# Row gathers that also wait for the Gram matrices of the tile before last, and both Gram halves of a tile in one run

## The chip, the cores and the metric

The kernel runs on one core of a Trainium2 chip. The metric is the device time of one execution in microseconds (us). Before the change it is 433.67 us, the median of three runs (431.08, 433.67, 434.4). The profile is one further execution with the hardware profiler on.

## What is computed

2048 samples have 27 feature vectors of 128 numbers each: one dense vector (`r_bottom_output`) and 26 rows looked up in tables by `ids`. For each sample the kernel forms the 27x27 Gram matrix of its features, takes the 351 products above the diagonal, appends the dense vector, and runs a three-layer network.

```python
all_emb = jnp.concatenate([bottom_output[:, None, :], embeddings], axis=1)
gram = jnp.einsum('bfd,bgd->bfg', all_emb, all_emb)
z = gram[:, _TRIU_I, _TRIU_J]
h = jnp.concatenate([z, r_bottom_output], axis=1)
h = jnp.maximum(h @ W_top1 + b_top1, 0.0)     # 479 -> 512
h = jnp.maximum(h @ W_top2 + b_top2, 0.0)     # 512 -> 256
y = h @ W_top3                                # 256 -> 1
```

## The kernel before

The samples are cut into 16 tiles of 128. Two tiles make a pair (index `i`, 8 pairs; the tile in the pair is `p`, 0 or 1, so tile number 2i+p), and two pairs make a wide group of 512 samples (index `q`, 4 groups).

A tile's features reach the transposed array `embT` in two ways. Eight features come from tables of 1000 rows and are *looked up by matrix product*: VectorE (DVE) builds one-hot matrices from the ids (`build_onehot`, L479), TensorE (PE) multiplies them with the tables (`look_up`, L358), ScalarE (ACT) copies the result out of PSUM (L553) and places it (`place_lookups`, L560). The other 18 features are *gathered*: GpSimd (POOL) issues one indirect DMA per feature (`gather`, L335) that brings 128 rows into the row buffer `rows[p]`. There are two row buffers, so tile t uses the buffer that tile t-2 used. The 18 gathers fall into six groups. PE transposes a group (`turn`, L370) when its gathers have landed, and DVE copies it into `embT` (L225).

When `embT` holds all 27 features of a tile, PE computes its Gram matrices (`grams`, L384): 128 small products, in two halves of 64 samples with a PSUM tile each. The profile counts 128 matmul instructions for each half. ACT copies the halves out (`move_gram`, L215), the SP queue packs them into `z` by DMA (`pack`, L296), and PE runs the network on a pair (`mlp`, L416 to L436) with ACT's activations (L596, L604).

All engines run programs written out by hand, and are tied by semaphores only. POOL's program is a plain row of gathers, tile after tile. Before the 18 gathers of tile 2i+p, from tile 2 on, it waits for two things (L328, L329): the six groups of tile 2i+p-2 are transposed (`group_turned`), and DVE has copied this tile's ids (`ids_staged`). DVE makes that copy (`stage_ids`, L470) at fixed places of its own program.

PE's program alternates two phases for a pair i. In `look_up_phase(i)` it computes the Gram matrices of tile 2i-1, does eight half look-ups, and transposes tile 2i. In `mlp(i-1)` it runs the network for the pair before, computes the Gram matrices of tile 2i and transposes tile 2i+1. In both, the first Gram half, the first transposed group, a step of the phase and the second Gram half follow each other; where k is 0 in the look-up phase, the Gram half stands ahead of the look-up step instead of behind it. At the start, PE does the look-ups of the whole first wide group, the transposes of tiles 0 and 1, and then the Gram matrices of tile 0, before the first look-up phase.

Of the kernel before, what the change touches and what calls it, by code (L numbers as in the profile page):

```python
# [1 line left out]

# [48 lines left out]
HALVES = 2  # L75
# [21 lines left out]
def tower(nc, bottomT, ids, ids_looked, tables, W1, b1, W2, b2, W3, out):  # L97
# [18 lines left out]
    with ExitStack() as ctx:  # L116
# [3 lines left out]
        def sem(name):  # L120
            return ctx.enter_context(nc.semaphore(name))
# [58 lines left out]
        gram_done = sem("gram_done")  # L180
# [19 lines left out]
        def halves_of(k):  # L200

            return [(n, half) for n in range(SET * k, SET * (k + 1)) for half in range(2)]
# [25 lines left out]
        def pack_last(engine, queue):  # L228

            engine.wait_ge(h1_done, M1 * LAST)  # L230
            engine.wait_ge(last_moved, 2 * HALVES)
            for f, g, row, n in LAST_PACKS[queue]:
                engine.dma_start(z[row:row + n, :, P:PAIR], gram[g:g + n, f:f + CHUNKS, P:PAIR]  # L233
                                 ).then_inc(last_packed[queue], 16)
# [78 lines left out]
        @block.gpsimd  # L313
        def _(pool):
            pool.memset(identity[:], 0.0).then_inc(identity_zero, 1)
            pool.wait_ge(identity_zero, 1)
            pool.affine_select(out=identity[:], in_=identity[:], compare_op=ALU.not_equal, fill=1.0, base=0,
                               pattern=[[-1, P]], channel_multiplier=1).then_inc(identity_ready, 1)


            pool.iota(row_number_i[:], pattern=[[VROWS, VCHUNKS]], base=0, channel_multiplier=1).then_inc(numbers_made, 1)

            pool.memset(w1[:, 0:CHUNKS, :], 0.0).then_inc(w1_zero, 1)


            def gather(i, p, first):
                if not first:
                    pool.wait_ge(group_turned, NG * (2 * i + p - 1))  # L328
                    pool.wait_ge(ids_staged, 2 * i + p - 1)  # L329
                else:  # L330
                    pool.wait_ge(first_ids_loaded[p], 16)
                pool.sem_inc(tile_begun, 1)
                for g, features in enumerate(GROUPS):
                    for f in features:
                        pool.indirect_dma_start(  # L335
                            rows[p][:, GATHERED.index(f), :], None, tables[f - 1],
                            bass.IndirectOffsetOnAxis(ap=ids_now[p][:, f - 1:f], axis=0),
                        ).then_inc(gathered[p][g], 16)

            for p in range(2):  # L340
                gather(0, p, True)
            with pool.Fori(1, NPAIR_TILES) as i:
                for p in range(2):
                    gather(i, p, False)
            pack_last(pool, "pool")

        @block.tensor
        def _(pe):
# [26 lines left out]
            def grams(i, p, h, first=False):  # L375
                pe.wait_ge(group_placed, NG * (2 * i + p + 1))
                pe.wait_ge(bottom_placed, i + 1)
                pe.wait_ge(lookup_placed, NPLACES * (i + 1))
                if not first:
                    pe.wait_ge(gram_moved, HALVES * (2 * i + p - 1) + h + 1)  # L380
                for q in range(PER_QUAD):
                    for c in range(NQUAD):
                        e = embT[:, P * p + (h * NQUAD + c) * PER_QUAD + q, :]
                        mm = pe.matmul(gram_ps[h][QUAD * c:QUAD * c + F, q, :], e, e, start=True, stop=True)  # L384
                mm.then_inc(gram_done, 1)
# [3 lines left out]
            def look_up_phase(i, q=None, k=None):  # L389
                halves = halves_of(k) if q is not None else []  # L390
                for m in range(max(len(halves), NG)):
                    if k == 0 and m < HALVES:
                        grams(i - 1, 1, m)
                    if m < len(halves):
                        look_up(q, *halves[m])
                    if k != 0 and m < HALVES:
                        grams(i - 1, 1, m)
                    if m < NG:
                        turn(i, 0, m)

# [2 lines left out]
            def mlp(j, b, width=PAIR, at=0, grams_of=None, turn_of=None, first=False, last=False):  # L403
                if last:
                    for q in LAST_PACKS:
                        pe.wait_ge(last_packed[q], 16 * len(LAST_PACKS[q]))
                else:
                    pe.wait_ge(z_packed, PACKED * (j + 1))
                for m in range(M1):
                    if m == 0 and not first:  # L410
                        pe.wait_ge(y_ready, j)
                    if m >= 2:
                        pe.wait_ge(h1_ready, M1 * j + m - 1)
                    for k, n in enumerate(chunk_rows):
                        x = z[0:n, k, at:at + width] if k < CHUNKS else bottom[b][:, at:at + width]
                        mm = pe.matmul(mlp_ps[m % 2][:, 0:width], w1[0:n, k, P * m:P * m + P], x,  # L416
                                       start=(k == 0), stop=(k == CHUNKS))
                    mm.then_inc(h1_done, 1)
                    if grams_of is not None and m < HALVES:
                        grams(grams_of, 0, m)  # L420
                    if turn_of is not None:
                        turn(turn_of, 1, m)
                for m in range(M2):
                    for k in range(M1):
                        if m == 0:

                            pe.wait_ge(h1_ready, M1 * j + max(k + 1, M1 - 1))
                        mm = pe.matmul(mlp_ps[m % 2][:, 0:width], w2[:, k, P * m:P * m + P], h1[:, k, 0:width],  # L428
                                       start=(k == 0), stop=(k == M1 - 1))
                    mm.then_inc(h2_done, 1)  # L430
                    if turn_of is not None:
                        for g in range(M1 + m, NG, M2):
                            turn(turn_of, 1, g)
                for k in range(M2):
                    pe.wait_ge(h2_ready, M2 * j + k + 1)
                    mm = pe.matmul(y_ps[:, 0:width], w3[:, k:k + 1], h2[:, k, 0:width], start=(k == 0), stop=(k == M2 - 1))  # L436
                mm.then_inc(y_done, 1)
# [7 lines left out]
            for h in range(HALVES):  # L445
                grams(0, 0, h, True)
            look_up_phase(1, 1, 0)
            pe.wait_ge(weights_loaded, 16 * WEIGHT_LOADS)
            mlp(0, 0, grams_of=1, turn_of=1, first=True)
            look_up_phase(2, 1, 1)  # L450
            mlp(1, 1, grams_of=2, turn_of=2)
            with pe.Fori(2, NWIDE) as q:
                for k in range(2):
                    i = 2 * q - 1 + k
# [92 lines left out]
        def _(act):  # L547
# [36 lines left out]
            def move_gram(i, p, h, first=False):  # L584
                if p == 0 and h == 0 and not first:
                    act.wait_ge(z_packed, PACKED * i)
                move_gram_half(act, act.copy, gram_moved, i, p, h, range(NQUAD))
# [3 lines left out]
            def mlp(j, column, width=PAIR, grams_of=None, first=False):  # L591
                for m in range(M1):
                    act.wait_ge(h1_done, M1 * j + m + 1)
                    if m == 0 and not first:
                        act.wait_ge(h2_done, M2 * j)
                    act.activation(h1[:, m, 0:width], mlp_ps[m % 2][:, 0:width], ACT.Relu,  # L596
                                   bias=bias1[:, m:m + 1]).then_inc(h1_ready, 1)
                    if grams_of is not None and m < HALVES:
                        move_gram(grams_of, 0, m)
                for m in range(M2):  # L600
                    act.wait_ge(h2_done, M2 * j + m + 1)
                    if m == 0 and not first:
                        act.wait_ge(y_done, j)
                    act.activation(h2[:, m, 0:width], mlp_ps[m % 2][:, 0:width], ACT.Relu,  # L604
                                   bias=bias2[:, m:m + 1]).then_inc(h2_ready, 1)
                act.wait_ge(y_done, j + 1)
                if not first:
                    act.wait_ge(y_stored, 16 * j)
                act.copy(y[:, 0:width], y_ps[:, 0:width]).then_inc(y_ready, 1)
                act.wait_ge(y_ready, j + 1)  # L610
                act.dma_start(out[:, bass.ds(column, width)], y[:, 0:width]).then_inc(y_stored, 16)
# [25 lines left out]
            with act.Fori(2, NWIDE) as q:  # L637
                for k in range(2):
                    i = 2 * q - 1 + k
# [39 lines left out]
```

## Time and profile before

| | |
|---|---|
| time, median of 3 runs | 433.67 us (431.08 to 434.4) |
| span of the profiled execution | 701.2 us |
| PE busy | 383.4 us, 55% of the span |
| PE weight loads | 294.9 us, 42% |
| POOL busy | 286.0 us, 41% |
| DVE busy | 168.3 us, 24% |
| ACT busy | 153.0 us, 22% |

The span runs from the first to the last instruction; of the profiled execution no other time is given. Note that it is 267.5 us longer than the median of the runs that were not profiled. Where a line says "<-issue", the engine waited for nothing that the profile shows. A time is from the span's start. In the timeline views a line gives the start, the length, the engine, the source line, the operation, what it writes and reads, the count of merged instructions (x), and in brackets the idle time ahead of it with what ended that.

### The profile page before, as it was taken

Reading aid. Unit: us, or ns where it says so; the run is one execution under the profiler, and the core shown is the slowest. Engines: PE = TensorE matmul, PEld = TensorE weight load, DVE = VectorE, ACT = ScalarE, POOL = GpSimd, SP = SyncE. Lnnn points to the kernel's source line nnn. Section 1 sums busy time; section 2 is a strip of 40 time slices with the busy share of each in tenths; the row PEclk is TensorE's granted clock in tenths of the full one; section 3 lists DMA queues with packets and bytes.
Section 4 is the critical chain, followed back from the end, with each engine's and each line's share of the span. In section 5 each row is a group of like instructions: output and inputs, shape, how many; then the busy total and the mean of one; then the engine's idle time right before and its main releaser. Section 6 shows DMA issues by size and latency. Waiting matters only on the chain.

```text
span 701.2 us, 12532 instructions
## 1 busy us (share of the span) xinstructions
PE 383.4 (55%) x5364; PEld 294.9 (42%) x5364; DVE 168.3 (24%) x375; ACT 153.0 (22%) x264; POOL 286.0 (41%) x299
## 2 busy tenths in 40 slices
PE   1550931691845829268193663728638194562587
PEld 0440720571724617146171542616426173441476
DVE  3440910160311502125030330304304050010220
ACT  1240210440302403032030421205012041210343
POOL 6545677027063360723607144170442706335001
PEclk9885875695775958569586785857859587595599
DMA  5456232032011310103102041020310211111100
GB/s 144 131 124 173 70 98 53 11 95 53 12 42 28 102 49 8 51 21 100 49 9 53 22 107 39 18 54 23 99 38 21 52 25 44 28 31 45 26 12 13
DMA packets 29295, 38.06 MB, mean 54 GB/s; under 512 B 8954, under 2 KB 19169, under 8 KB 29244
## 3 DMA queue, kind: packets, MB, share of 16 engines
q0 software_dynamic: 9312, 18.94, 10.6%
q1 hardware_dynamic: 16944, 16.78, 8.9%
q10 hardware_dynamic: 2988, 1.56, 0.8%
q8 instruction: 44, 0.72, 0.4%
q14 instruction: 7, 0.06, 0.0%
HBM read 34.16 MB, written 0.01 MB: 49 GB/s over the span
## 4 chain that ended last, share of the span: by engine, by line
PE 52%; issue 41%; DMA 4%; ACT 2%; SPq 0%; DVE 0%; ACTq 0%; DVEq 0%
PE looked_ps L358 18%; PE gram_ps L384 15%; PE mlp_ps L416 9%; PE turned L370 5%; PE mlp_ps L428 4%; DMA gram<-tbl 3%; ACT embT L560 1%; PE mlp_ps L436 1%; ACT gram L215 1%; SPq L233 0%; DMA z<-gram 0%; ACT staged L553 0%; DVE onehot L479 0%; ACT parts L566 0%; ACT embT L225 0%
## 5 line engine op out<-in xcount | busy, mean ns | idle before, releaser
L335 POOL DMA_INDIRECT rows<-tbl,ids_now x288 | 282.1, 980 | 359.4 <-DVE ids_now L470 252.0
L384 PE MATMUL gram_ps<-embT 128*27 128x27 f32 x4096 | 108.7, 206 | 260.4 <-issue 252.1
L384 PEld LDWEIGHTS gram_ps<-embT 128*27 128x27 f32 x4096 | 75.8, 117 | 299.3 <-issue 298.6
L358 PE MATMUL looked_ps<-onehot,parts 125*128 125x512 f32 x512 | 143.3, 431 | 50.9 <-issue 27.2
L479 DVE TENSOR_SCALAR onehot<-ids_wide,row_number 128x512 fp32r<-128x512 int32 x256 | 106.9, 483 | 149.7 <-PE looked_ps L358 122.2
L215 ACT COPY gram<-gram_ps 27x432 f32<-27x432 f32 x124 | 63.4, 511 | 357.8 <-PE gram_ps L384 331.1
L358 PEld LDWEIGHTS looked_ps<-onehot,parts 125*128 125x128 f32 x512 | 101.3, 207 | 75.7 <-issue 54.1
L225 DVE COPY embT<-turned 128x512 f32<-128x512 f32 (+2 forms) x84 | 49.6, 592 | 339.7 <-PE turned L370 339.5
L416 PE MATMUL mlp_ps<-z,w 126*128 126x256 f32 (+1 forms) x216 | 56.0, 401 | 1.9 <-DMA z<-gram 1.9
L370 PE MATMUL turned<-identity,rows 128*128 128x128 f32 x288 | 53.0, 301 | 2.5 <-issue 2.0
L416 PEld LDWEIGHTS mlp_ps<-z,w 126*128 126x128 f32 x216 | 41.7, 218 | 7.4 <-DMA z<-gram 2.2
L370 PEld LDWEIGHTS turned<-identity,rows 128*128 128x128 f32 x288 | 39.1, 154 | 12.9 <-issue 4.0
L553 ACT COPY staged<-looked_ps 128x512 f32<-128x512 f32 x32 | 18.6, 587 | 74.2 <-PE looked_ps L358 71.8
L428 PE MATMUL mlp_ps<-h,w 128*128 128x256 f32 (+1 forms) x144 | 30.5, 357 | 0.0
L560 ACT COPY embT<-staged 128x512 f32<-128x512 f32 (+1 forms) x24 | 30.4, 1363 | 0.1
L596 ACT ACTIVATE h<-mlp_ps,bias 128x256 f32<-128x256 f32 (+1 forms) x36 | 16.2, 450 | 44.6 <-PE mlp_ps L416 41.7
L428 PEld LDWEIGHTS mlp_ps<-h,w 128*128 128x128 f32 x144 | 24.0, 190 | 2.2
L416 PE MATMUL mlp_ps<-bottom,w 128*128 128x256 f32 (+1 forms) x72 | 21.6, 382 | 0.0
L233 POOL DMA_DIRECT2D z<-gram x3 | 1.8, 618 | 42.1 <-PE mlp_ps L416 42.1
L566 ACT CAST parts<-gram 125x1024 fp32r<-125x1024 f32 x8 | 8.3, 1051 | 34.7 <-DMA gram<-tbl 20.3
L416 PEld LDWEIGHTS mlp_ps<-bottom,w 128*128 128x128 f32 x72 | 14.6, 211 | 2.1
L497 DVE TENSOR_TENSOR parts<-gram,parts 125x1024 fp32r<-125x1024 f32 x8 | 9.8, 1219 | 19.4 <-ACT parts L566 19.4
(18 smaller groups left out, 41.0 us busy)
## 6 DMA issues: line engine op xcount, KB each, us to landing
ids_wide<-ids_looked SPq DMA_DIRECT2D x32, 256.0 KB
rows<-tbl,ids_now POOLq DMA_INDIRECT x288
gram<-tbl SPq DMA_DIRECT2D x6, 500.0 KB
bottom<-bottomT SPq DMA_DIRECT2D x8, 128.0 KB
gram<-tbl ACTq DMA_DIRECT2D x2, 500.0 KB
z<-gram SPq DMA_DIRECT2D x7, 78.0 KB
w<-W ACTq DMA_DIRECT2D x1, 512.0 KB
z<-gram SPq DMA_DIRECT2D x7, 69.0 KB
```

The lines of the kernel that those rows point to most:

```text
L215: ins = copy(gram[0:F, :, s:s + PER_QUAD], gram_ps[h][QUAD * c:QUAD * c + F, :, :].rearrange("f s g -> f g s"))
L225: copy(embT[:, P * p:P * p + P, features[0]:features[-1] + 1:step], turned[(NG * p + g) % 2][:, 0:n, :].rearrange("p f s -> p s f")).then_ ...
L335: pool.indirect_dma_start(rows[p][:, GATHERED.index(f), :], None, tables[f - 1], bass.IndirectOffsetOnAxis(ap=ids_now[p][:, f - 1:f], axis=0),
L358: mm = pe.matmul(looked_ps[n % 2][:], parts[0:VROWS, n, part, HALF_CHUNKS * half + c, :], onehot[half][0:VROWS, c, :], start=(half == 0 an ...
L370: mm = pe.transpose(turned[b][:, k, :], rows[p][:, GATHERED.index(f), :], identity[:])
L384: mm = pe.matmul(gram_ps[h][QUAD * c:QUAD * c + F, q, :], e, e, start=True, stop=True)
L416: mm = pe.matmul(mlp_ps[m % 2][:, 0:width], w1[0:n, k, P * m:P * m + P], x, start=(k == 0), stop=(k == CHUNKS))
L428: mm = pe.matmul(mlp_ps[m % 2][:, 0:width], w2[:, k, P * m:P * m + P], h1[:, k, 0:width], start=(k == 0), stop=(k == M1 - 1))
L479: ins = dve.tensor_scalar(onehot[half][:, c, :], ids_wide[:, n % SET, :], row_number[:, k:k + 1], None, ALU.is_equal)
L553: act.copy(staged[:, n, :], looked_ps[n % 2][:]).then_inc(looked_staged, 1)
L560: act.copy(embT[:, :, features[0]:features[-1] + 1:step], staged[:, n:n + len(features), PAIR * b:PAIR * (b + 1)].rearrange("p n s -> p s ...
L596: act.activation(h1[:, m, 0:width], mlp_ps[m % 2][:, 0:width], ACT.Relu, bias=bias1[:, m:m + 1]).then_inc(h1_ready, 1)
```

## The change

The wait of POOL ahead of a tile's gathers gets a third condition: all Gram halves up to those of tile 2i+p-2 are computed (`gram_done`). PE issues both Gram halves of a tile in one run, where the first half stood before; ACT moves both halves of the pair's first tile in one run, behind the first activation of `mlp`.

```diff
                 if not first:
                     pool.wait_ge(group_turned, NG * (2 * i + p - 1))
                     pool.wait_ge(ids_staged, 2 * i + p - 1)
+                    pool.wait_ge(gram_done, HALVES * (2 * i + p - 1))
...
             def look_up_phase(i, q=None, k=None):
...
-                    if k == 0 and m < HALVES:
-                        grams(i - 1, 1, m)
+                    if k == 0 and m == 0:
+                        for h in range(HALVES):
+                            grams(i - 1, 1, h)
                     if m < len(halves):
                         look_up(q, *halves[m])
-                    if k != 0 and m < HALVES:
-                        grams(i - 1, 1, m)
+                    if k != 0 and m == 0:
+                        for h in range(HALVES):
+                            grams(i - 1, 1, h)
...
-                    if grams_of is not None and m < HALVES:
-                        grams(grams_of, 0, m)
+                    if grams_of is not None and m == 0:
+                        for h in range(HALVES):
+                            grams(grams_of, 0, h)
...
-                    if grams_of is not None and m < HALVES:
-                        move_gram(grams_of, 0, m)
+                    if grams_of is not None and m == 0:
+                        for h in range(HALVES):
+                            move_gram(grams_of, 0, h)
```

The new file also lacks 24 empty lines at its top, so its line numbers are lower: the gathers are L313, the Gram products L362, the look-ups L336, the transposes L348, the first layer L396.

First, POOL's program from the first two tiles' gathers on, before the change. The names in brackets are the semaphores that an instruction waits for; the branch L342 is the loop over pairs.

```order
L335 DMA rows<-tbl,ids_now 128x128 [waits first_ids_loaded1]
L335 DMA rows<-tbl,ids_now 128x128 x17
L342 UNCONDITIONAL_BRANCH
L342 ISA
L335 DMA rows<-tbl,ids_now 128x128 [waits group_turned,ids_staged]
L335 DMA rows<-tbl,ids_now 128x128 x17
```

The same place of POOL's program after the change.

```order
L313 DMA rows<-tbl,ids_now 128x128 [waits first_ids_loaded1]
L313 DMA rows<-tbl,ids_now 128x128 x17
L320 UNCONDITIONAL_BRANCH
L320 ISA
L307 REGISTER_ALU [waits ids_staged,group_turned]
L313 DMA rows<-tbl,ids_now 128x128 [waits gram_done]
L313 DMA rows<-tbl,ids_now 128x128 x17
```

No gather moved; the first gather of each tile in the loop now has a third semaphore ahead of it, and the 17 others stand behind it in the queue.

Second, PE's program in the second look-up phase, before the change: a half look-up is 8 products, a Gram half is 64, and the transposes stand in groups of 4 and 3.

```order
L358 MATMUL looked_ps<-onehot,parts 128x512 x8
L384 MATMUL gram_ps<-embT 27x27 x64
L370 MATMUL turned<-identity,rows 128x128 x4
L358 MATMUL looked_ps<-onehot,parts 128x512 x8
L384 MATMUL gram_ps<-embT 27x27 x64
L370 MATMUL turned<-identity,rows 128x128 x3
```

The same place of PE's program after the change.

```order
L336 MATMUL looked_ps<-onehot,parts 128x512 x8
L362 MATMUL gram_ps<-embT 27x27 x128
L348 MATMUL turned<-identity,rows 128x128 x4
L336 MATMUL looked_ps<-onehot,parts 128x512 x8
L348 MATMUL turned<-identity,rows 128x128 x3
```

The second Gram half moved up past one group of four transposes and one half look-up. In `mlp` it moves in the same way past a group of transposes and one step of the first layer.

## Rows read from the trace of the kernel before

**Rows 1.** The page's span, and its waits by engine, longest totals (us, times, longest).

```profile
span 701.2 us, 12532 instructions
...
PE gram_ps L384 <- issue: 252.1, 274, 3.7
POOL rows L335 <- DVE ids_now L470: 252.0, 12, 28.5
```

**Rows 2.** Groups by line: the gathers and the Gram products.

```profile
L335 POOL DMA_INDIRECT rows<-tbl,ids_now x288 | 282.1, 980 | 359.4 <-DVE ids_now L470 252.0 <-issue 93.1 <-DMA ids_now<-ids 14.4
...
L384 PE MATMUL gram_ps<-embT 128*27 128x27 f32 x4096 | 108.7, 206 | 260.4 <-issue 252.1 <-ACT embT L560 7.4 <-ACT gram L215 0.8
```

**Rows 3.** Timeline of 298 to 352 us, all engines: one tile in steady state.

```profile
302.14 0.95 POOL L335 DMA_INDIRECT rows<-tbl,ids_now  x1 [0.30 <-issue]
...
310.44 1.27 PE L384 MATMUL gram_ps<-embT 128*27 128x27 f32 x128
...
322.38 0.38 PE L370 MATMUL turned<-identity,rows 128*128 128x128 f32 x2
...
324.85 0.21 DVE L470 COPY ids_now<-ids_all 128x26 int32 x1
325.88 0.95 POOL L335 DMA_INDIRECT rows<-tbl,ids_now  x1 [22.79 <-DVE ids_now L470]
...
328.15 0.71 PE L384 MATMUL gram_ps<-embT 128*27 128x27 f32 x44
...
347.15 0.95 POOL L335 DMA_INDIRECT rows<-tbl,ids_now  x1 [0.30 <-issue]
...
351.24 0.72 PE L384 MATMUL gram_ps<-embT 128*27 128x27 f32 x41 [0.50 <-issue]
```

**Rows 4.** Busy time by stretch; columns: us, PE, PEld, DVE, ACT, POOL, granted PE clock, DMA share, GB/s.

```profile
306.00:328.00 22.00, 21.97 (x218) 17.73 (x218) 13.32 (x32) 10.05 (x15) 1.82 (x2) 0.90 0.25 70
351.90:368.40 16.50, 16.50 (x208) 13.09 (x205) 6.67 (x15) 6.82 (x14) 1.29 (x2) 0.92 0.04 10
```

**Rows 5.** Timeline of PE alone, 349 to 372 us: end of the network, next Gram half.

```profile
365.05 0.38 PE L370 MATMUL turned<-identity,rows 128*128 128x128 f32 x2
...
366.31 2.12 PE L358 MATMUL looked_ps<-onehot,parts 125*128 125x512 f32 x8
368.36 0.70 PE L384 MATMUL gram_ps<-embT 128*27 128x27 f32 x44
```

**Rows 6.** Timeline of POOL alone, 60 to 130 us: tiles 1, 2 and 3.

```profile
64.01 0.95 POOL L335 DMA_INDIRECT rows<-tbl,ids_now  x1 [0.31 <-issue]
74.83 0.95 POOL L335 DMA_INDIRECT rows<-tbl,ids_now  x1 [9.87 <-issue]
...
81.04 1.28 POOL L335 DMA_INDIRECT rows<-tbl,ids_now  x1 [0.30 <-issue]
82.63 3.21 POOL L335 DMA_INDIRECT rows<-tbl,ids_now  x1 [0.30 <-issue]
...
102.02 0.95 POOL L335 DMA_INDIRECT rows<-tbl,ids_now  x1 [0.30 <-issue]
```

**Rows 7.** Timeline of 0 to 140 us, all engines: the start.

```profile
73.86 0.17 DVE L470 COPY ids_now<-ids_all 128x26 int32<-128x26 int32 x1
...
79.75 3.25 DVE L479 TENSOR_SCALAR onehot<-ids_wide,row_number 128x512 fp32r<-128x512 int32 x8
...
91.13 2.02 ACT L560 COPY embT<-staged 128x1024 f32<-128x1024 f32 x1
...
93.29 0.55 PE L384 MATMUL gram_ps<-embT 128*27 128x27 f32 x43 [2.98 <-ACT embT L560]
```

**Rows 8.** Timeline of 640 to 702 us, all engines: the end.

```profile
643.50 0.95 POOL L335 DMA_INDIRECT rows<-tbl,ids_now  x1 [0.30 <-issue]
...
678.49 0.38 PE L370 MATMUL turned<-identity,rows 128*128 128x128 f32 x2
```

## Prediction

> **What bounds the kernel now.** I read the span and the waits first. The reader is to see that the profiled execution is not the execution that is timed: its span is 701.2 us against a median of 433.67, an excess of 267.5 us, and one line of waits is nearly as large, 252.1 us in which PE sat ahead of a Gram product and waited for nothing that the profile shows [rows 1]. The groups by line put that wait on 4096 Gram matmuls that are busy for only 108.7 us in all [rows 2].
>
> The timeline shows when it occurs. A Gram half that runs while POOL is quiet takes 1.27 us for 128 matmuls. The next one starts at 328.15, after POOL has begun a tile's gathers at 325.88; 44 matmuls pass at full pace, the others trickle, and the last 41 go at 351.24, when the gathers have ended [rows 3]. So in the profile a Gram half that meets gathers lasts 23.8 us, POOL meanwhile finishes its tile, and then waits 22.79 us until PE has transposed and DVE has copied the ids. That wait of POOL adds up to 252.0 us over 12 tiles [rows 1]. The profiled kernel takes turns: gathers, then PE.
>
> The timed kernel cannot do so. Without the 252.1 us the span would be 449.1, still above the median. I therefore read the stall as something that the timed runs have little or none of, and ask what bounds the kernel then.
>
> POOL: a gather is 0.95 us, and the next follows 0.30 later, so 1.25 each [rows 3], and 18 of them 22.5 us a tile. PE: between the slow halves it works from 306.0 to 328.15 (22.1 us) and from 351.9 to 368.4 (16.5 us); with the two slow halves at their free price of 1.27 us each that is 41.1 us a pair, 20.6 a tile, and the first two stretches are busy throughout at a granted clock of 0.90 and 0.92 [rows 4]. POOL's 22.5 is more than PE's 20.6. Without the stall POOL issues gathers without a break, from tile 2 on, and PE keeps up with 1.9 us a tile to spare.
>
> A check of that reading: tile 2's gathers start at 74.83, tile 3's at 102.02 [rows 6], and 13 tiles from there at 22.5 us end at 394.5. That leaves 39.2 us of the 433.67 for the end and for what lies around the span. In the trace the end is 22.7 us from the last transpose of tile 15, and 56.8 us from the last gather with stalls inside [rows 8]. 39.2 is between these.
>
> **The change part by part.** *The new wait at the start.* Tile 2's gathers are released in the trace by the transposes of tile 0 and by the ids, copied at 73.86, and start at 74.83 [rows 6, 7]. With the change they also wait for both Gram halves of tile 0. PE issues these only behind all look-ups of the first wide group: the last placement by ACT begins at 91.13 and takes 2.02, and the first Gram matmul follows at 93.29 [rows 7]. Two halves at 1.27 end at 95.8, and POOL has nothing else to do: all 252 remaining gathers stand behind this wait. So tile 2 starts 21.0 us later.
>
> Some of this comes back. Tile 2's gathers meet DVE's work in the trace: beside one-hot builds a gather takes 1.28 instead of 0.95, one even 3.21 [rows 6, 7], and the 18 take 27.19 us (74.83 to 102.02) where 22.5 is the undisturbed price. Started at 95.8 they end at 118.3 if undisturbed, or at 123.0 if they are disturbed as much as before. Tile 3 then starts 16.3 or 21.0 us later than 102.02. The casts of the tables are over by then, but other one-hots are not. I take 17, near the undisturbed row.
>
> *The new wait in the loop.* Tile t's gathers wait for tile t-2's Gram halves. When POOL is through with tile t-1, 22.5 us have passed since the last gather of t-2. In the trace a tile's Gram work begins 5.8 us after its last transpose where it falls in the network phase (322.38 to 328.15) [rows 3] and 3.3 us after it where it falls in the look-up phase (365.05 to 368.36) [rows 5]; 2.5 us for two halves make 8.3 and 5.8 us. More than 14 us are left. I take nothing for this wait; if PE fell behind by more than that, each us would be paid 13 times.
>
> *Both halves back to back.* No instruction is added. The second half comes earlier by a transpose group and one step, and ACT's second activation comes later by one Gram move. Both sit on engines that have room beside POOL. The one gain they could bring is an earlier `z`, which PE needs a phase later. I take nothing, with 1.9 us a tile as the bound either way, since that is PE's margin.
>
> *What the change is able to separate.* With POOL busy throughout, tile t-2's Gram products run while tile t-1 is gathered, before and after. The new wait does not part them, so even a remnant of the stall would stay where it is as long as PE's margin covers it.
>
> The row says that Gram matmuls crawl beside gathers: 23.8 us against 1.27 [rows 3]. The Trainium skill, page "SBUF — State Buffer", section "Who interferes with whom", says "DMA never contends with a compute engine." By the row taken at its word, parting them would be worth up to 252 us of the span; by the rule the transfers cost the matmuls nothing, and the change has only its delay. The trace disagrees with the rule at its face, and the timed median, lower than the span without the stall, agrees with it.
>
> The sum: 433.67 + 17 + 0 + 0 = 450.7, say 451 us, 4.0% slower. In the terms of the trace it is the last gather's end moved from 394.5 to about 411.5. The likeliest case's own range is 446 to 458, from the ends of the first term and 1 us a tile for PE in parts of the loop.
>
> **The rivals.** *Faster: the stall is real and the gathers are quicker.* The 0.30 us between gathers could be the recording's; POOL would need 18 x 0.95 = 17.1 us a tile. The timed kernel takes (433.67 - 102.02 - 22.7) / 13 = 23.8 us a tile, so 3.2 us above PE's 20.6 would then be a remnant of the Gram stall, and the change would part it from the gathers: 13 x 3.2 = 41.6 us gained, less 16 at the start, so about 408. For it speaks the size of the stall in the profile; against it that it needs two departures from the rows at once, and that the pitch of 1.25 holds whether PE stalls or not [rows 3, 6].
>
> *No change: PE bounds the timed runs.* If the pitch is nearer 0.95 and PE takes the 23.8 us itself, at a lower granted clock than 0.90, the late start is hidden. PE does tile 0's Gram products at 93.29 in either kernel, and turns tile 2 only after more Gram work and a look-up. It would wait 0 to 3 us for the first groups: about 435. Against it: the busy stretches show a high clock [rows 4].
>
> *Slower still: the new wait bites in the loop.* If PE lags by a phase, as in the trace, Gram halves come later than POOL is free. From 14 us of lag on, each further us costs 13: with 1 us, 464.
>
> **How the numbers follow.** Forecast 0.60, faster 0.18, no change 0.16, slower still 0.06. The three runs differ by 0.8%, so about 1% can be told from no change. Slower by over 1% is the forecast and the last rival, 0.66; within 1% is 0.16; faster 0.18. The range is 423 to 464: it holds the forecast, no change, the milder part of the faster rival (which runs from no gain to 408 as the remnant grows from nothing to 3.2 us), and the start of the last one.
>
> **What would show it.** In the changed kernel's profile the gap of POOL between tiles 1 and 2 should grow from 9.87 us to about 31, ended by a Gram product, and tile 2's gathers should start near 96. The profiled span can fall by a great deal, since in the profile the wait does part gathers and Gram products; that says nothing on the timed runs. I am wrong if the time is below 433: then the stall is in the timed runs too. If it is between 434 and 438, PE was the bound.

## The result, and the profile after

The changed kernel takes 455.6 us (median of four runs, 453.8 to 458.4) against 433.6 before: ratio 1.051, 95% interval 1.046 to 1.056, or 22 us more. The forecast was 451, slower, with a range of 423 to 464.

The span of the changed kernel's profile is 456.6 us. For the kernel before, another profile was taken (the first experiment below); its span is 435.3 us. The execution shown in rows 1 to 8, at 701.2 us, is an exception: no other execution of that kernel, some sixty in all, took more than 438 us. From here on, "before" means the second profile.

The page of the changed kernel, the span and the busy times; below, the same two lines of the kernel before.

```profile
span 456.6 us, 12560 instructions
...
PE 333.5 (73%) x5364; PEld 269.5 (59%) x5364; DVE 169.4 (37%) x375; ACT 153.0 (34%) x264; POOL 291.7 (64%) x299
```

```profile
span 435.3 us, 12532 instructions
...
PE 324.6 (75%) x5364; PEld 260.0 (60%) x5364; DVE 170.0 (39%) x375; ACT 152.8 (35%) x264; POOL 295.9 (68%) x299
```

The reader is to see that no engine has more work by an amount that matters: PE is up 8.9 us, POOL down 4.2. The 21.3 us between the two spans are a wait. The waits of the changed kernel name it (engine, line, releaser; us in total, times, longest); it answers to the POOL line of [rows 1].

```profile
POOL rows L313 <- PE gram_ps L362: 38.8, 7, 36.9
```

Of 38.8 us, one wait has 36.9, and six others share 1.9. The timeline of POOL in the changed kernel shows where it stands. The rows are the last gather of tile 1, the first of tile 2, the first of tile 3, and the last of all; they answer to [rows 6] and [rows 8].

```profile
63.74 0.95 POOL L313 DMA_INDIRECT rows<-tbl,ids_now  x1 [0.30 <-issue]
101.61 0.94 POOL L313 DMA_INDIRECT rows<-tbl,ids_now  x1 [36.92 <-PE gram_ps L362]
...
125.15 0.94 POOL L313 DMA_INDIRECT rows<-tbl,ids_now  x1 [0.30 <-issue]
...
428.26 0.94 POOL L313 DMA_INDIRECT rows<-tbl,ids_now  x1 [0.30 <-issue]
```

The same four places in the kernel before:

```profile
63.59 0.94 POOL L335 DMA_INDIRECT rows<-tbl,ids_now  x1 [0.30 <-issue]
75.65 0.96 POOL L335 DMA_INDIRECT rows<-tbl,ids_now  x1 [11.11 <-issue]
...
102.63 0.95 POOL L335 DMA_INDIRECT rows<-tbl,ids_now  x1 [0.30 <-issue]
...
406.18 0.94 POOL L335 DMA_INDIRECT rows<-tbl,ids_now  x1 [0.30 <-issue]
```

Tile 2 starts 26.0 us later, tile 3 22.5, and the last gather 22.1. Between tile 2's first gather and the last one lie 251 steps, which take 326.7 us after and 330.5 before, 1.30 and 1.32 us each. POOL runs almost without a break in both, and the delay of the start is carried to the end.

### The profile page after: what moved, and what is told of

It is laid out like the page before. It is cut to its first block, busy times and chain, and to the rows that moved or that the text cites. A ratio compares the mean times of both kernels' runs of the same rounds, so it can differ in the third digit from the quotient of the medians.

```text
span 456.6 us, 12560 instructions
## 1 busy us (share of the span) xinstructions
PE 333.5 (73%) x5364; PEld 269.5 (59%) x5364; DVE 169.4 (37%) x375; ACT 153.0 (34%) x264; POOL 291.7 (64%) x299
## 3 DMA queue, kind: packets, MB, share of 16 engines
q0 software_dynamic: 9312, 18.94, 16.2%
## 4 chain that ended last, share of the span: by engine, by line
PE 36%; POOL 29%; issue 21%; DMA 10%; ACT 2%; SPq 1%; DVE 1%; POOLq 0%; ACTq 0%; DVEq 0%
POOL rows L313 29%; PE looked_ps L336 13%; PE mlp_ps L396 8%; PE gram_ps L362 6%; DMA gram<-tbl 5%; DMA rows<-tbl,ids_now 5%; PE turned L348 4%; PE mlp_ps L409 3%; ACT embT L541 1%; PE mlp_ps L417 1%; SPq L209 1%; DMA z<-gram 1%; DVE onehot L460 0%; ACT staged L534 0%; ACT parts L547 0%
## 5 line engine op out<-in xcount | busy, mean ns | idle before, releaser
L313 POOL DMA_INDIRECT rows<-tbl,ids_now x288 | 287.8, 999 | 138.5 <-issue 84.7
L336 PE MATMUL looked_ps<-onehot,parts 125*128 125x512 f32 x512 | 147.5, 440 | 51.8 <-issue 28.7
L336 PEld LDWEIGHTS looked_ps<-onehot,parts 125*128 125x128 f32 x512 | 104.4, 214 | 76.9 <-issue 53.7
L460 DVE TENSOR_SCALAR onehot<-ids_wide,row_number 128x512 fp32r<-128x512 int32 x256 | 108.6, 489 | 89.4 <-PE looked_ps L336 60.0
L362 PE MATMUL gram_ps<-embT 128*27 128x27 f32 x4096 | 58.0, 203 | 41.9 <-issue 32.5
L191 ACT COPY gram<-gram_ps 27x432 f32<-27x432 f32 x124 | 63.3, 511 | 56.5 <-PE gram_ps L362 54.0
L362 PEld LDWEIGHTS gram_ps<-embT 128*27 128x27 f32 x4096 | 49.5, 115 | 53.7 <-issue 49.5
L348 PE MATMUL turned<-identity,rows 128*128 128x128 f32 x288 | 52.1, 297 | 25.4 <-DMA rows<-tbl,ids_now 23.6
L348 PEld LDWEIGHTS turned<-identity,rows 128*128 128x128 f32 x288 | 38.6, 152 | 38.9 <-DMA rows<-tbl,ids_now 20.4
L396 PE MATMUL mlp_ps<-z,w 126*128 126x256 f32 (+1 forms) x216 | 53.8, 390 | 1.9 <-DMA z<-gram 1.9
L396 PEld LDWEIGHTS mlp_ps<-z,w 126*128 126x128 f32 x216 | 40.5, 213 | 7.0 <-DMA z<-gram 2.2
L577 ACT ACTIVATE h<-mlp_ps,bias 128x256 f32<-128x256 f32 (+1 forms) x36 | 16.1, 450 | 57.7 <-PE mlp_ps L396 57.5
L396 PE MATMUL mlp_ps<-bottom,w 128*128 128x256 f32 (+1 forms) x72 | 21.1, 376 | 0.0
L586 ACT ACTIVATE h<-mlp_ps,bias 128x256 f32<-128x256 f32 (+1 forms) x18 | 8.1, 451 | 24.4 <-PE mlp_ps L409 24.4
L396 PEld LDWEIGHTS mlp_ps<-bottom,w 128*128 128x128 f32 x72 | 14.2, 207 | 1.8
```

The source lines that it names most:

```text
L191: ins = copy(gram[0:F, :, s:s + PER_QUAD], gram_ps[h][QUAD * c:QUAD * c + F, :, :].rearrange("f s g -> f g s"))
L313: pool.indirect_dma_start(rows[p][:, GATHERED.index(f), :], None, tables[f - 1], bass.IndirectOffsetOnAxis(ap=ids_now[p][:, f - 1:f], axis=0),
L336: mm = pe.matmul(looked_ps[n % 2][:], parts[0:VROWS, n, part, HALF_CHUNKS * half + c, :], onehot[half][0:VROWS, c, :], start=(half == 0 an ...
L348: mm = pe.transpose(turned[b][:, k, :], rows[p][:, GATHERED.index(f), :], identity[:])
L460: ins = dve.tensor_scalar(onehot[half][:, c, :], ids_wide[:, n % SET, :], row_number[:, k:k + 1], None, ALU.is_equal)
```

## The experiments

Each kernel is compared with the kernel before on the same chip.

**The kernel before again** (no edit).

> The kernel before, profiled once more. Theory A (the stall of the Gram products belongs to the profiled execution and comes with this program): timed near 433.6 us, profiled span near 700 us again, Gram halves of some 24 us. Rival (the long profile was a single odd execution): a profiled span near 432 us, with Gram halves of 1.3 to 4 us beside running gathers, as in the changed kernel's profile.

433.0 us, ratio 1.000 (0.997 to 1.004), profiled span 435.3. So the rival holds: the long profile was one odd execution. Two rows of this profile's timeline, a Gram half and the gathers around it, answer to the 23.8 us of [rows 3].

```profile
225.25 0.94 POOL L335 DMA_INDIRECT rows<-tbl,ids_now  x1 [0.30 <-issue]
...
226.21 1.65 PE L384 MATMUL gram_ps<-embT 128*27 128x27 f32 x128
...
226.50 1.22 POOL L335 DMA_INDIRECT rows<-tbl,ids_now  x1 [0.30 <-issue]
```

128 Gram matmuls pass in 1.65 us while POOL issues gathers. What slowed them in the 701 us execution was not found.

**The third wait alone**, the halves at their old places.

```diff
                     pool.wait_ge(group_turned, NG * (2 * i + p - 1))
                     pool.wait_ge(ids_staged, 2 * i + p - 1)
+                    pool.wait_ge(gram_done, HALVES * (2 * i + p - 1))
```

> The kernel before with the third wait alone, the Gram halves at their old places. Theory A (the late start of tile 2's gathers is the whole cost): 451 to 458 us, as with the full change. Rival B (the two halves in one run cost part of it, by the later activation or the later look-up): nearer to 440. Rival C (the wait is met later when the second half stands behind a transpose of the next tile): above 460, with waits of POOL for PE in every tile.

454.0 us, ratio 1.050 (1.045 to 1.055): +20.5 us. The wait is nearly the whole of the change, and POOL's waits for PE are 33.9 us, of which 33.0 stand before tile 2:

```profile
98.07 0.94 POOL L336 DMA_INDIRECT rows<-tbl,ids_now  x1 [32.97 <-PE gram_ps L385]
```

This is theory A.

**The order of the halves alone**, run twice. The edit is against the changed kernel.

```diff
                     pool.wait_ge(ids_staged, 2 * i + p - 1)
-                    pool.wait_ge(gram_done, HALVES * (2 * i + p - 1))
```

> The changed kernel without the third wait: only the order of the halves is changed. Theory A: 433 us, within 1% of before (430 to 437). Rival B: 437 to 445. If the Gram stall were part of the timed runs and the order relieved it, below 430.

> The order of the halves alone once more, as the partner of the wait from tile 6 on. Theory A: 433 to 437 us.

435.2 and 433.6 us, ratios 1.0048 (1.0015 to 1.0081) and 1.0047 (1.0011 to 1.0084). The order costs some 2 us, little but twice above zero. Together with the wait, 20.5 + 2.0 = 22.5, against 22.0 for the full change. The group of the Gram matmuls, here and in the kernel before, shows what went up (busy, mean ns, then idle time ahead of it by releaser):

```profile
L361 PE MATMUL gram_ps<-embT 128*27 128x27 f32 x4096 | 59.4, 203 | 43.0 <-issue 33.8 <-ACT embT L540 6.3 <-DVE embT L201 0.9
```

```profile
L384 PE MATMUL gram_ps<-embT 128*27 128x27 f32 x4096 | 55.4, 199 | 25.9 <-issue 17.4 <-ACT embT L560 5.7 <-DVE embT L225 0.9
```

Idle time of PE between Gram matmuls for which the profile shows no reason rises from 17.4 to 33.8 us. In the timeline it is a pause inside a double half that two single halves mostly don't have: of pauses over 0.5 us there are 20 here and 10 in the kernel before, and 5 of those 10 stand where that kernel too issues more than 128 Gram matmuls in one run (tile 0, and both tiles of the last pair). One place as an example, first the halves in one run, then the halves apart:

```profile
254.58 2.94 PE L361 MATMUL gram_ps<-embT 128*27 128x27 f32 x206 [1.05 <-ACT embT L540]
259.32 0.62 PE L361 MATMUL gram_ps<-embT 128*27 128x27 f32 x50 [1.80 <-issue]
```

```profile
257.73 1.80 PE L384 MATMUL gram_ps<-embT 128*27 128x27 f32 x128 [1.05 <-ACT embT L560]
...
261.78 1.83 PE L384 MATMUL gram_ps<-embT 128*27 128x27 f32 x128
```

The 16.4 us more are mostly covered by PE's room, its wait for gathered rows, which is measured below: it falls from 28.1 us to 10.5.

```profile
PE turned L347 <- DMA rows<-tbl,ids_now: 10.5, 3, 6.3
```

**The third wait from tile 4 on** (the changed kernel without it for tiles 2 and 3). The last argument of `gather` is new and leaves the wait out.

```diff
-            with pool.Fori(1, NPAIR_TILES) as i:
+            for p in range(2):
+                gather(1, p, False, False)
+            with pool.Fori(2, NPAIR_TILES) as i:
```

> The changed kernel with the third wait left out for tiles 2 and 3 only and kept for tiles 4 to 15. Theory A: the start is as before, the wait in the loop is free: 433 us (430 to 437). Rival C (the wait costs in the loop too): 440 to 452, with POOL waiting for a Gram product in most tiles.

441.5 us, ratio 1.020 (1.013 to 1.027): 8 us more than before, of which some 2 are the order of the halves. Neither text is right: the time is in the range of rival C, but the waits in most tiles that it names are not there. POOL's timeline shows one long wait, ahead of tile 4; the other three for Gram products add up to 1.5 us. The profile puts the long one down to a transpose, but PE's timeline shows that tile 2's Gram products end at 130.1, and POOL goes on 0.8 us later, as it does behind tile 0's in the full change (100.8 to 101.6) and with the wait alone (97.3 to 98.1).

```profile
121.43 0.94 POOL L314 DMA_INDIRECT rows<-tbl,ids_now  x1 [0.30 <-issue]
130.94 0.95 POOL L314 DMA_INDIRECT rows<-tbl,ids_now  x1 [8.56 <-PE turned L351]
```

```profile
125.22 2.09 PE L365 MATMUL gram_ps<-embT 128*27 128x27 f32 x206
129.49 0.62 PE L365 MATMUL gram_ps<-embT 128*27 128x27 f32 x50 [2.18 <-issue]
```

PE, which begins its first Gram products only near 92, is too late with tile 2's for POOL at tile 4. In the full change the first wait has already delayed POOL past this point.

**The third wait from tile 6 on**, run twice. The edit is the one above with `range(1, 3)` for the pairs and a loop from 3.

> The changed kernel with the third wait left out for tiles 2 to 5 and kept for tiles 6 to 15. With the wait kept from tile 4 on, 8 us were left, and the profile showed one wait of 8.6 us ahead of tile 4's gathers and 1.5 us in the rest of the loop. Theory A (the wait costs at the start of the pipeline alone, where PE is late with its Gram products): 432 to 437 us. Rival C (the wait costs something in every tile): 437 to 441, about the same 8 us as with the wait from tile 4 on, less one eleventh.

> The wait from tile 6 on once more, beside the order of the halves alone on the same chip, since the first look (437.9, ratio 1.005 to 1.024) lay between the theories. Theory A: within 2 us of the halves alone. Rival C: 3 us or more above them.

437.9 us (ratio 1.005 to 1.024), and again 436.6 (1.005 to 1.011). That is 3.0 above the halves alone on the same chip (433.6) by the medians, but 1.5 by the two ratios (1.0082 against 1.0047), and the intervals overlap. By the first measure rival C holds, by the second theory A. In the second profile POOL waits 3.2 us for Gram products, in six pieces. So the wait in the loop costs 0 to 3 us, and this stays unsettled.

**An earlier start of the kernel before.** SP loads tile 1's ids right behind tile 0's, and the last two tables and the next id rows ahead of W1; DVE copies tile 2's ids ahead of its fifth one-hot.

```diff
             load_first_ids(0)
+            load_first_ids(1)
...
-            load_first_ids(1)
...
+            for n in range(SMALL_SLOTS, NL):
+                sp.wait_ge(low_cast, n - SMALL_SLOTS + 1)
+                load_small(sp, n)
+            for n in range(SET, NL):
+                load_wide(0, n, True)
             sp.wait_ge(w1_zero, 1)
...
             for n in range(NL):
+                if n == SET:
+                    dve.wait_ge(ids_loaded, 16)
+                    dve.wait_ge(group_turned, NG)
+                    stage_ids(2, 0)
                 for half in range(2):
                     build_onehot(0, n, half, True)
...
```

> The kernel before with an earlier start: tile 1's ids are loaded first, the last tables and id rows ahead of W1, and DVE copies tile 2's ids before its fifth one-hot. Theory A (the row of gathers on POOL bounds the kernel, so what matters is when tile 2's gathers start): tile 2's gathers start 10 to 22 us earlier than 75.7 and the time falls by about as much, to 410 to 425 us. Rival (PE or the transfers at the start bound it): 430 to 435.

421.8 us, ratio 0.976 (0.968 to 0.983), the fastest version here. Tile 2's gathers start at 56.2 instead of 75.7, and 12 us of these 19.5 reach the end. Tile 3's are at 85.4 instead of 102.6: tile 2's own gathers now take 29.2 us, since more of them fall beside table casts and one-hots. Tile 4's then wait 4.3 us for their ids, which the kernel before does not.

```profile
56.19 0.94 POOL L335 DMA_INDIRECT rows<-tbl,ids_now  x1 [0.30 <-issue]
...
62.79 2.52 POOL L335 DMA_INDIRECT rows<-tbl,ids_now  x1 [0.30 <-issue]
...
85.41 0.94 POOL L335 DMA_INDIRECT rows<-tbl,ids_now  x1 [0.31 <-issue]
...
112.70 0.94 POOL L335 DMA_INDIRECT rows<-tbl,ids_now  x1 [4.26 <-DVE ids_now L470]
```

**The same earlier start under the change.**

> The same earlier start under the changed kernel. Theory A: the third wait again costs the distance from the time at which POOL would be free to the end of tile 0's Gram products, 15 to 25 us above the earlier start without the change. If the delay belonged to the start order of before alone: within 5 us of it.

445.0 us, ratio 1.029 (1.021 to 1.036), 23.2 above the version without the change. POOL is free at 57.5 and waits 32.0 us for tile 0's Gram products.

```profile
89.50 0.95 POOL L313 DMA_INDIRECT rows<-tbl,ids_now  x1 [32.01 <-PE gram_ps L362]
```

The price of the wait is not tied to one order of the start; it is the distance from POOL's being free to the end of tile 0's Gram products, less what comes back behind it. Here tile 2 starts 33.3 us later than without the change; its gathers take 23.4 us instead of 29.2, and the wait of 4.3 us for tile 4's ids is no longer met, so tile 4 starts 23.5 later.

**One more gather a tile** in the kernel before, into a row of the buffer that nothing reads. The row buffer is one row longer, and PE's wait for the first group counts the added gather.

```diff
+                pool.indirect_dma_start(
+                    rows[p][:, len(GATHERED), :], None, tables[GATHERED[0] - 1],
+                    bass.IndirectOffsetOnAxis(ap=ids_now[p][:, GATHERED[0] - 1:GATHERED[0]], axis=0),
+                ).then_inc(gathered[p][0], 16)
                 for g, features in enumerate(GROUPS):
...
```

> The kernel before with one more gather in each tile, into an extra row of the buffer that nothing reads: 1.25 us of POOL a tile. Theory A (POOL is the bound): 14 tiles in the loop pay it, 17.5 us, and tile 1 a little: 450 to 454 us. Rival (PE is the bound): under 437.

450.0 us, ratio 1.044 (1.034 to 1.053), 16.2 us more for 17.5 us of added issue in the loop. POOL bounds the kernel. PE's waits for gathered rows go up, from the second of these lines (before) to the first:

```profile
PE turned L374 <- DMA rows<-tbl,ids_now: 40.1, 17, 6.1
```

```profile
PE turned L370 <- DMA rows<-tbl,ids_now: 28.1, 10, 6.3
```

**One Gram half more a tile** in the kernel before: the first half is computed twice, to the same values.

```diff
-                for q in range(PER_QUAD):
+                for q in [*range(PER_QUAD)] * (2 if h == 0 else 1):
```

> The kernel before with the first Gram half of every tile computed twice: 128 more short matmuls a tile on PE, 1.3 to 3.9 us each by the profiles taken so far. Theory A (PE has room beside POOL's 23.5 us a tile): the time rises by 0 to 10 us, less than a fifth of the 21 to 62 us that PE issues, to 433 to 444. Rival (PE is the bound): 455 us or more.

468.3 us, ratio 1.079 (1.072 to 1.087): 35 us more, and the expectation of theory A is missed. The group of the Gram matmuls says why, against the line of before above.

```profile
L384 PE MATMUL gram_ps<-embT 128*27 128x27 f32 x6144 | 86.3, 201 | 51.5 <-issue 41.6 <-ACT embT L560 5.8
```

Busy time is up by 30.9 us and idle time ahead of these matmuls by 25.6, so the 16 repeated halves cost 56.5 us, 3.5 each. PE's room is its wait for gathered rows, 28.1 us in all or 2.0 a tile in the mean of the loop; here no such wait is left. Beyond that PE takes over as the bound: 56.5 - 28.1 = 28.4, near the 30.1 between the spans of the two profiles, though short of the 35 between the medians. The room is not spread evenly. The first of the ten waits in the kernel before ends at 199.5 us:

```profile
199.47 0.43 PE L370 MATMUL turned<-identity,rows 128*128 128x128 f32 x2 [0.95 <-DMA rows<-tbl,ids_now]
```

Up to there, where POOL has just begun tile 7, PE never waits for rows and has no room; over the eight tiles from 7 to 14 it is 3.5 us a tile (an estimate, 28.1 / 8). So POOL bounds the kernel before, but PE is only 2 us a tile behind it in the mean.

## Why the prediction was right

*That the stall of the profile is not in the timed runs* was right, and is now shown rather than argued: the second profile has no Gram half of 24 us, though nearly every one meets gathers. The rule of the Trainium skill, page "SBUF — State Buffer", section "Who interferes with whom", that DMA does not contend with a compute engine, agrees as far as the stall goes, with 128 matmuls in 1.65 us beside gathers. The 23.8 us of [rows 3] stay an exception without a cause. Beside gathers the halves of the second profile that have no pause still take 1.5 to 2.2 us, against 1.27 beside a quiet POOL in [rows 3] and 1.5 behind the last gather of the same profile (2.09 and 0.96 us for two halves, their pause left out); whether the gathers are the reason, no run here shows. What I did not foresee is that the trace itself was the odd execution, and not profiling that made it so.

*That POOL bounds the kernel, with 1.9 us a tile of room on PE* was right in the bound: one more gather a tile costs 16.2 us for 17.5 added. That PE's room comes out at 2.0 us in the mean is in part luck. POOL's tile takes 23.5 us (tile 4's start at 126.55 to tile 15's at 384.96, 11 tiles), not 22.5, since gathers beside DVE's work are longer than 0.95; PE's own share is then some 21.5 (an estimate, 23.5 - 2.0), not 20.6, and its Gram halves take more than 1.27. The two errors cancel, and the mean hides that PE has no room for the first seven tiles. The bounds of the forecast's check were too wide to find this: 39.2 us were left for the end and what lies around the span, where the second profile has 29.1 from the last gather on. The faster rival needed quicker gathers; the pitch is 1.32 us in the loop. The rival in which PE bounds the timed runs is refuted by the extra gather.

*The new wait at the start* was the right term with the right mechanism, and it was sized at 17 where tile 3 came 22.5 us later and the wait alone cost 20.5 us of time. POOL's gap is ended by a Gram product as forecast, but it is 36.9 us, not about 31, and tile 2 starts at 101.6, not near 96. Against the 16.3 of the undisturbed reckoning: PE's first Gram matmul came at 95.81, not 93.29 (+2.5); from there to POOL's start passed 5.8 us, not 2.5 (+3.3), for tile 0's 256 matmuls (the 177 and the first 79 of the 127 below) have a pause of 1.54 in them, are slower than 1.27 a half, and POOL goes on 0.8 us behind the last; tile 2's gathers took 23.5 us, not 22.5 (+1.0); and tile 3 of before starts at 102.63, not 102.02 (-0.6). The upper end given for the term, 21.0, was also too low for tile 3, and the lower end of the likeliest range, 446, follows from no term: 433.67 + 16.3 is 450. The Gram matmuls of the changed kernel at this place:

```profile
95.81 2.27 PE L362 MATMUL gram_ps<-embT 128*27 128x27 f32 x177 [3.00 <-ACT embT L541]
...
99.62 1.80 PE L362 MATMUL gram_ps<-embT 128*27 128x27 f32 x127 [1.54 <-issue]
```

*The new wait in the loop* at nothing was right within 3 us for tiles 6 to 15. The 14 us of room, read from a tile in the middle of the loop, did not hold for tile 4: when POOL is not delayed first, it waits there 8.6 us. In the change itself that is covered by the earlier wait.

*Both halves back to back* at nothing, with 1.9 us a tile as the bound, was nearly right: it costs 2 us in all. PE pays 16.4 us more of pauses, 1.0 a tile, which the forecast did not have, and its room takes most of that.

## What to carry to other kernels

In this kernel a wait added to a queue that never rests was paid once, at the first place where it was not yet met, and most of it stayed (tile 2 26.0 us later, the end 22); look for that place in the fill of the pipeline before reckoning the steady state. Compare the span of a profile with the timed runs before reading anything in it: here a wait of 252 us existed in one execution only. And measure the room of the second engine by its own wait for the first, and look where in the kernel that wait stands, since it tells how far the first can be sped up.

## What was not expected

A run of 256 short Gram matmuls pauses for 1 to 2.5 us inside, where two runs of 128 mostly don't (206 matmuls, 1.80 us of nothing, 50 more). The Trainium skill, page "Runtime: NRT & Kernel Launch", section "Instruction fetch mechanics", says that instructions are fetched in blocks of 16 KiB, 256 instructions, and that crossing a block is mostly hidden. A Gram half is 128 matmuls and 128 weight loads, so one block by that figure. The queue of instructions in the changed kernel's page moves about 16 KB a packet, which agrees with the block (packets, MB, share of the DMA engines):

```profile
q8 instruction: 44, 0.72, 0.6%
```

The kept traces go further. In the halves alone each of the 20 pauses over 0.5 us ends 1.2 to 2.0 us after such a packet has ended, and so does each of the 10 in the kernel before. The pause shown above has its packet in the window from 255.8 to 260 us (first line), and the 16 added Gram halves bring 16 packets more (second line).

```profile
q8 instruction: 1, 0.02, 1.5%
```

```profile
q8 instruction: 60, 0.98, 0.9%
```

So the pauses end with the arrival of blocks, and that they are waits for them is very likely; they are then not hidden here. No run takes the fetches away, so it is not proved. The stall of the 701 us execution is another matter: between 328.15 and 351.24 us, where its matmuls trickle [rows 3], no such packet starts.
